# Two score passes of an attention stage issued unit by unit, with the maxima's parts on VectorE

**Profiler page.** How to read it: one execution, slowest core, us unless ns; L and a number is a source line. 1 busy time by engine, 2 the same in 40 slices (tenths; PEclk the granted TensorE clock), 3 DMA queues, 4 the chain that set the end, 5 groups by cost and what they waited for, 6 DMA issues and landing times. The chain is left out here.

```text
span 1074.0 us, 15057 instructions
## 1 busy us (share of the span) xinstructions
PE 785.8 (73%) x4892; PEld 479.4 (45%) x4892; DVE 533.2 (50%) x1198; ACT 421.1 (39%) x934; POOL 424.0 (39%) x679
## 2 busy tenths in 40 slices
PE   2466877887869779779778677787878359999940
PEld 0223433443434434334334333353467348888830
DVE  5214554554545545535553553156467226666645
ACT  1111242434443343434433345263466136666620
POOL 1213234433343343343343223264477724444420
PEclk9666898988988979889889788896979759999975
DMA  6046342443334154153424700251200013333359
GB/s 222 28 80 143 55 83 71 75 75 80 75 60 109 46 113 71 45 109 60 82 63 80 205 4 2 63 172 46 90 23 24 25 48 89 94 90 92 92 170 339
DMA packets 82357, 93.79 MB, mean 87 GB/s; under 512 B 39087, under 2 KB 71000, under 8 KB 79082
## 3 DMA queue, kind: packets, MB, share of 16 engines
q1 hardware_dynamic: 69482, 76.69, 30.8%
q0 software_dynamic: 5504, 11.54, 3.0%
q10 hardware_dynamic: 7296, 4.59, 1.3%
HBM read 61.73 MB, written 30.67 MB: 86 GB/s over the span
## 5 line engine op out<-in xcount | busy, mean ns | idle before, releaser
L659 DVE TENSOR_REDUCE nmax<-s_b 128x1 f32<-128x512 f32 (+3 forms) x512 | 213.8, 478 | 151.9 <-PE s_b L464 151.9
L587 ACT ACTIVATE probs_t<-t_b 128x512 f32<-128x512 f32 (+1 forms) x384 | 172.7, 537 | 188.8 <-issue 127.8
L1377 PE MATMUL ebank<-ew_hi,split 128*128 (+1 forms) x624 | 151.8, 306 | 12.2 <-DVE x L1551 6.4
L477 PE MATMUL t_b<-qs,ks 99*128 99x512 bf16 (+3 forms) x512 | 109.0, 326 | 46.7 <-ACT probs_t L587 32.6
L460 PE MATMUL s_b<-ks,qs 96*128 96x512 bf16 (+3 forms) x512 | 127.9, 324 | 6.2 <-DVE nmax L659 5.9
L1377 PEld LDWEIGHTS ebank<-ew_hi,split 128*128 128x128 f32 (+1 forms) x624 | 108.7, 193 | 29.6 <-issue 19.6
L501 PE MATMUL ot_b<-probs_t,vh 128*32 128x512 f32 (+3 forms) x1024 | 100.5, 543 | 27.8 <-POOL probs_t L418 23.4
L1354 POOL DMA_INDIRECT yr_d<-arena x72 | 69.0, 959 | 98.5 <-DVE arena L1581 96.4
L415 POOL TENSOR_SCALAR_AFFINE_SELECT probs_t<-probs_t 128x384 f32<-128x384 f32 x128 | 66.3, 518 | 88.8 <-ACT probs_t L587 88.8
L464 PE MATMUL s_b<-causal,ident_b 128*128 128x128 bf16 x512 | 100.3, 232 | 0.0
L393 POOL TENSOR_TENSOR arena<-arena,zeros 128x512 bf16<-128x512 f32 x32 | 33.2, 1038 | 161.7 <-DVE arena L699 161.7
(11 more groups left out here) (191 smaller groups left out, 1332.3 us busy)
## 6 DMA issues: line engine op xcount, KB each, us to landing
stack_d<-arena SPq DMA_DIRECT2D x16, 768.0 KB, 4.2
qs<-stack_d SPq DMA_DIRECT2D x96, 128.0 KB, 4.4
arena<-yr_d SPq DMA_DIRECT2D x16, 512.0 KB, 10.2
arena<-in_w_dram SPq DMA_DIRECT2D x9, 704.0 KB, 4.3
ks<-stack_d SPq DMA_DIRECT2D x16, 384.0 KB, 7.8
arena<-disp_d SPq DMA_DIRECT2D x36, 128.0 KB, 2.6
arena<-in_x_t_dram SPq DMA_DIRECT2D x8, 512.0 KB, 5.5
ks<-stack_d SPq DMA_DIRECT2D x16, 256.0 KB, 8.7
```

Of the source, the lines that this page charges most:

```text
L477: last = nc.tensor.matmul(t_b[u][:, at:at + S - kt * P], ks[:, ring(g), g % HALF, kt * P:(kt + 1) * P], qs[:, ring(g), g % HALF, kt * P:S] ...
L587: nc.scalar.activation(probs_t[:, group % 2, g % GH, u * S:u * S + m], t_b[u][:, 0:m], ACT.Exp).then_inc(exp_done, 1)
L659: v.tensor_reduce(nmax[:, g // GH % 2, g % GH * NQ + qt:g % GH * NQ + qt + 1], s_b[u][:, at:at + (qt + 1) * P], AX_X, ALU.max, negate=True ...
L1377: last = nc.tensor.matmul(y_b(n), h(c, m), w[0:m, bass.ds(e, 1), c, :].rearrange("p a n -> p (a n)"), start=c == 0 and i == 0, stop=c == F ...
```

**Old kernel.**

| | before |
|---|---|
| median of 3 runs | 1068.68 us (1065.85 to 1074.32) |
| the profiled execution, its own time | 1075.73 us |
| span of its profile | 1074.0 us |
| TensorE busy in the span | 785.8 us (73%) |
| VectorE busy | 533.2 us (50%) |
| ScalarE busy | 421.1 us (39%) |
| GpSimd busy | 424.0 us (39%) |
| mean granted TensorE clock | 0.857 |

**Reference program.**

```python
dg, db = conditions @ down_gamma, conditions @ down_beta        # one row per sample
w_down = down_project * dg + db                                 # and w_up in the same way
hs = relu(x @ w_down) @ w_up + x
q, k, v = split(layernorm(hs) @ w_qkv.T)                        # 16 heads of 16
sim = where(causal_mask, -big, (q * 16**-0.5) @ k.T)
out = softmax(sim) @ v
x = x + out
```

**Change tried.** The three bf16 parts of a group's turned maxima are all made by VectorE, where GpSimd made the second and third. The turn itself comes one step earlier. The product of the condition column with `modw` reads the column of `condt` where it lies, and the copy to `cond_cur` by GpSimd is gone. TensorE issues unit 0 of the row-major scores of head s, unit 0 of the key-major scores of head s-8, then unit 1 of both, then unit 2 of both. ScalarE copies `ot` behind the exponentials of its step instead of ahead of them, `fold_group` stands behind the projections and the turn, and `normalise` and `add_heads` come one step later.

```diff
     def shift_of(s):
-        q, left = divmod(s - GH - 1, GH)
+        q, left = divmod(s - GH, GH)
...
 # GpSimd
-                    if name == "MD":
-                        if n > 0:
-                            pool.wait_ge(proj_full, proj(n - 1, "MU") + 1)
-                        g.tensor_copy(cond_cur[:], condt[:, n:n + 1]).then_inc(cond_ready, 1)
                     project(n, name)
-                if shift_of(s) is not None:
-                    shift_split(shift_of(s))
                 if 0 <= s - LAG < HEADS:
                     clear_future(s - LAG)
-                if weighed(s - 1) is not None:
-                    add_heads(weighed(s - 1))
+                if weighed(s - 2) is not None:
+                    add_heads(weighed(s - 2))
...
 # TensorE
-                    pe.wait_ge(cond_ready, n + 1)
-                    last = nc.tensor.matmul(proj_b[:, 0:2 * HID], cond_cur[:].broadcast_to([P, P]),
+                    pe.wait_ge(cond_in, 16)
+                    last = nc.tensor.matmul(proj_b[:, 0:2 * HID], condt[:, n:n + 1].broadcast_to([P, P]),
                                             modw[:, 0:2 * HID], start=True, stop=True)
...
             for s in STEPS:
-                if 0 <= s < HEADS:
-                    scores(s)
-                if 0 <= s - LAG < HEADS:
-                    scores_by_key(s - LAG)
-                if weighed(s - 1) is not None:
-                    fold_group(weighed(s - 1))
+                for u in range(3):
+                    if 0 <= s < HEADS:
+                        scores(s, u)
+                    if 0 <= s - LAG < HEADS:
+                        scores_by_key(s - LAG, u)
                 for n, name in at_step[s]:
                     project(n, name)
                 if shift_of(s) is not None:
                     shift_turn(shift_of(s))
+                if weighed(s - 1) is not None:
+                    fold_group(weighed(s - 1))
                 if weighed(s) is not None:
                     weigh_group(weighed(s))
...
 # ScalarE
             for s in STEPS:
+                if 0 <= s - LAG < HEADS:
+                    exponentials(s - LAG)
                 if weighed(s - 1) is not None:
                     act.wait_ge(pv_done, weighed(s - 1) + 1)
                     nc.scalar.activation(ot[:], ot_b[:], ACT.Copy).then_inc(ot_ready, 1)
-                if s > STEPS[0] and shift_of(s - 1) is not None:
+                if shift_of(s - 1) is not None:
                     shift_rows(shift_of(s - 1))
-                if 0 <= s - LAG < HEADS:
-                    exponentials(s - LAG)
...
 # VectorE, shift_split
                 since(dve, shift_in[q % 2], 16 * SHIFT * (q // 2))
-                since(dve, shift_done, q - 1)
                 v.tensor_copy(shift_p[:, q % 2, 0, :], proj_b[0:GH * NQ, 0:P]).then_inc(shift_first, 1)
                 dve.wait_ge(shift_first, q + 1)
                 v.tensor_tensor(shift_r[:, q % 2, :], proj_b[0:GH * NQ, 0:P], shift_p[:, q % 2, 0, :], ALU.subtract
                                 ).then_inc(proj_free, 1)
+                dve.wait_ge(proj_free, proj(q, "SH") + 1)
+                v.tensor_copy(shift_p[:, q % 2, 1, :], shift_r[:, q % 2, :]).then_inc(shift_second, 1)
+                dve.wait_ge(shift_second, q + 1)
+                v.tensor_tensor(shift_p[:, q % 2, 2, :], shift_r[:, q % 2, :], shift_p[:, q % 2, 1, :], ALU.subtract
+                                ).then_inc(shift_done, 1)
...
-                if weighed(s - 1) is not None:
-                    normalise(weighed(s - 1))
+                if weighed(s - 2) is not None:
+                    normalise(weighed(s - 2))
```

More of the change, by code:

```diff
@@ L163, in attention @@
     causal = sb("causal", [P, P], BF16)
-    cond_cur = sb("cond_cur", [P, 1])
     modw = sb("modw", [P, NMOD])
@@ L214, in attention @@
         sem(n) for n in ("made", "ident_ready", "mask_ready", "spare_made"))
-    cond_in, cond_ready, mod_mul, wmod_ready = (
-        sem(n) for n in ("cond_in", "cond_ready", "mod_mul", "wmod_ready"))
+    cond_in, mod_mul, wmod_ready = (sem(n) for n in ("cond_in", "mod_mul", "wmod_ready"))
     proj_full, proj_free = sem("proj_full"), sem("proj_free")
@@ L363, in _ @@
                    channel_multiplier=1).then_inc(spare_made, 1)
-            pool.wait_ge(cond_in, 16)
             pool.wait_ge(consts_in, 4 * 16)
@@ L398, in project @@
                                     ).then_inc(split_done, 1)
[L400 to L406, removed]
             def clear_future(g):
@@ L449, in _, with scores @@
             pe.wait_ge(ones_ready, 1)
-            def scores(g):
+            def scores(g, u):
                 i, h = divmod(g, H)
-                if h % HALF == 0:
+                if h % HALF == 0 and u == 0:
                     pe.wait_ge(stack_in[h // HALF], STACK * (i + 1))
[L456 to L466, removed]
@@ L468, in scores_by_key @@
-            def scores_by_key(g):
-                if g % GH == 0:
+                since(pe, max_ready, 4 * (g - 1) + UNIT_DONE[u])
+                for qt, at in S_UNITS[u]:
+                    nc.tensor.matmul(s_b[u][:, at:at + (qt + 1) * P],
+                                     qs[0:KROWS, ring(g), g % HALF, qt * P:(qt + 1) * P],
+                                     ks[0:KROWS, ring(g), g % HALF, 0:(qt + 1) * P],
+                                     start=True, stop=False)
+                    last = nc.tensor.matmul(s_b[u][:, at + qt * P:at + (qt + 1) * P], ident_b[:], causal[:],
+                                            start=False, stop=True)
@@ L471, in scores_by_key @@
+                last.then_inc(s_full, 1)
+            def scores_by_key(g, u):
+                if g % GH == 0 and u == 0:
                     q = g // GH
                     pe.wait_ge(shift_in[q % 2], 16 * SHIFT * (q // 2 + 1))
[L473 to L480, removed]
+                since(pe, exp_done, 3 * (g - 1) + u + 1)
+                for kt, at in T_UNITS[u]:
+                    last = nc.tensor.matmul(t_b[u][:, at:at + S - kt * P],
+                                            ks[:, ring(g), g % HALF, kt * P:(kt + 1) * P],
+                                            qs[:, ring(g), g % HALF, kt * P:S], start=True, stop=True)
+                last.then_inc(t_full, 1)
@@ L521, in project @@
                 if name == "MD":
-                    pe.wait_ge(cond_ready, n + 1)
-                    last = nc.tensor.matmul(proj_b[:, 0:2 * HID], cond_cur[:].broadcast_to([P, P]),
+                    pe.wait_ge(cond_in, 16)
+                    last = nc.tensor.matmul(proj_b[:, 0:2 * HID], condt[:, n:n + 1].broadcast_to([P, P]),
                                             modw[:, 0:2 * HID], start=True, stop=True)
                 elif name == "MU":
-                    last = nc.tensor.matmul(proj_b[:, 0:2 * D], cond_cur[:].broadcast_to([P, P]),
+                    last = nc.tensor.matmul(proj_b[:, 0:2 * D], condt[:, n:n + 1].broadcast_to([P, P]),
                                             modw[:, 2 * HID:NMOD], start=True, stop=True)
```

**After the run.** Run time went down by 7.5%.

The kernel after takes 992.99 us (median of 4 runs, 983.24 to 994.68) against 1071.5 us before (1065.85 to 1075.35): a ratio of 0.9252, 95% interval 0.9174 to 0.9331, so 78.5 us less. The prediction was 1033 us with 1006 to 1058 as its range; the direction was right, the size less than half of what came.

What follows compares the result with a forecast made beforehand. The prediction took TensorE to set the pace, with only its idle time to win. Terms of 26 + 8 + 6 + 3 = 43 us, taken as 36 because shortened waits partly return elsewhere, gave 1033 us, range 1006 to 1058.

Steps and rivals of the forecast that it cites:

- Only TensorE's idle time can be won: Where the change acts: TensorE, busy 78.01 of 100 us at clock 0.90, sets the pace; only its idle time is winnable.
- The turn's leaving the projection: Turn of the maxima, no longer in steps where a projection always stood ahead: 6 of the listed 14.0 us won.
- the 10.6 us that TensorE waited for the DMA of the parts: TensorE's wait for the DMA of the maxima's parts: starting a step sooner wins 3 of 10.6 us.
- The 32.6 us that the key-major scores waited for exponentials: Key-major scores on TensorE: issue between row-major units, and exponentials ahead of the value copy, give ScalarE room; 8 us won.
- a term of 9 us: Turn of the maxima and DMA of its parts, counted at 6 us and 3 us of TensorE's waits.
- The interleaving and ScalarE's order: Key-major units between row-major ones, exponentials ahead of the value copy: 8 of 32.6 us of waits for exponentials won.
- The column and the cleared probabilities: TensorE's waits on GpSimd, 28.3 and 23.4 us: removing the first brings the second sooner, so half of 51.7, 26 us.
- VectorE's added operations: Two small operations added on VectorE, busy 52.12 of 100 us, fit in its idle half; no time counted.
- The feared way to the slow side: Late exponentials hold interleaved row-major units and VectorE's maxima; 32.6 us doubles, GpSimd waits move: about 1085 us; slower by over 1%: 0.05.

**Why the prediction was wrong.**

**The main cause.** The gain comes from one line: the turn of a group's maxima one step earlier. That line alone, in the kernel before, gives 996.99 us against 1073.2 us, 76 of the 78 us; with the turn alone put back into its old step in the kernel after, it takes 1039.76 us, 47 us more. How it works is seen in one group of the kernel before, in order of time, from the projection ahead of the turn to the exponentials behind it:

```profile
310.64 0.60 ACT L611 ACTIVATE arena<-proj_b 128x512 bf16<-128x512 f32 x1 [1.12 <-PE proj_b L551]
311.27 0.69 DVE L699 SCALAR_TENSOR_TENSOR arena<-proj_b,arena 128x512 f32<-128x512 f32 x1 [1.54 <-ACT arena L611]
...
312.01 0.39 PE L486 MATMUL proj_b<-ident,nmax 128*16 128x128 f32 x2 [1.41 <-DVE arena L699]
312.04 1.04 POOL L393 TENSOR_TENSOR arena<-arena,zeros 128x512 bf16<-128x512 f32 x1 [6.46 <-DVE arena L699]
...
313.13 0.71 PE L477 MATMUL t_b<-qs,ks 99*128 99x512 bf16 x4
313.16 1.16 POOL L397 TENSOR_TENSOR arena<-arena 128x512 bf16<-128x512 f32 x1
...
314.26 0.28 POOL L403 CAST shift_p<-shift_r 16x128 bf16<-16x128 f32 x1
...
314.62 0.42 POOL L405 TENSOR_TENSOR shift_p<-shift_r,shift_p 16x128 bf16<-16x128 f32 x1
...
315.07 1.79 ACTq L628 DMA_DIRECT2D qs<-shift_p  x3
...
316.91 1.36 ACT L587 ACTIVATE probs_t<-t_b 128x512 f32<-128x512 f32 x3 [5.67 <-issue]
...
317.56 1.05 PE L477 MATMUL t_b<-qs,ks 99*128 99x512 bf16 x4 [1.22 <-ACT probs_t L587]
```

The turn (L486) waits 1.41 us for the projection that uses its bank. The parts (L403, L405) wait behind GpSimd's two splits of that projection. ScalarE's program order has the DMA of the parts (L628) ahead of the exponentials. Their scores are all made by 313.84 us, the parts only by 315.04, and the three DMA issues take 1.79 us more; so ScalarE starts the exponentials at 316.91, after 5.67 us without one, of which 3.1 us lie behind the last of the scores. Then TensorE stands 1.22 us for the exponentials. With the turn a step earlier, in the kernel before and nothing else changed, the long value product follows it on TensorE:

```profile
304.71 0.39 PE L486 MATMUL proj_b<-ident,nmax 128*16 128x128 f32 x1 [0.69 <-ACT arena L599]
...
305.11 3.96 PE L501 MATMUL ot_b<-probs_t,vh 128*32 128x512 f32 x29
...
306.57 0.42 POOL L405 TENSOR_TENSOR shift_p<-shift_r,shift_p 16x128 bf16<-16x128 f32 x1
...
309.15 0.60 ACT L635 ACTIVATE ot<-ot_b 128x512 f32<-128x512 f32 x1 [4.50 <-PE ot_b L501]
309.16 1.79 ACTq L628 DMA_DIRECT2D qs<-shift_p  x3
```

The parts are ready at 306.99 us, while TensorE works on the value product, and ScalarE sends them at 309.16 us, behind the copy of `ot`, without a wait of their own. ScalarE's idle time ahead of exponentials, the DMA issues in it, falls from 188.6 to 105.1 us. Of the four steps per sample in which a turn falls, only two now have a projection ahead of it, where all four had one. The Trainium skill says in "Trainium Architecture — The Big Picture", section "Inside one NeuronCore", that each engine has its own instruction stream and the engines meet only through semaphores; by that rule a late semaphore holds all that stands behind it on its engine, and the trace agrees: the exponentials had all their scores at 313.84 us and stood behind the DMA of the parts until 316.91.

**"Only TensorE's idle time can be won" was false.** This is the first step that failed. In the attention stage TensorE's idle time fell by 46.5 us and its busy time by 45.5 us for the same products, as the mean granted clock went from 0.87 to 0.94; the prediction had the clock of 0.90 in view and put its gain at nothing. The two clocks alone make 35 of the 45.5 us (465.1 us times 0.87 over 0.94, an estimate); the other 10 us are not traced to a cause. Even the earlier turn alone took 49.9 us of idle and 28.1 us of busy time from a stage of 598 us, 465.1 us of it busy, as its row shows (by the same estimate, 0.87 to 0.90 makes 16 of the 28.1 us):

```profile
92.00:612.00 520.00, 437.01 (x3119) 245.38 (x3116) 291.37 (x752) 232.06 (x489) 222.23 (x450) 0.90 0.42 86
```

What one stall costs beyond itself is read from the kernel before in short stretches (TensorE's busy time comes second, the clock behind the fifth engine):

```profile
315.00:318.70 3.70, 2.30 (x14) 0.90 (x12) 0.00 (x0) 1.79 (x5) 1.45 (x4) 1.00 0.02 3
318.70:322.70 4.00, 0.00 (x0) 0.00 (x0) 2.28 (x5) 1.32 (x4) 3.04 (x5) 0.56 0.00 0
322.70:326.00 3.30, 3.17 (x15) 2.19 (x16) 1.73 (x4) 0.66 (x2) 1.62 (x4) 0.50 0.94 245
326.00:330.00 4.00, 4.00 (x19) 0.93 (x22) 0.00 (x0) 1.57 (x4) 1.34 (x2) 0.58 0.77 224
330.00:333.00 3.00, 3.00 (x37) 1.87 (x30) 1.66 (x5) 1.53 (x3) 0.82 (x3) 1.00 0.00 0
```

TensorE is idle for one stretch, and the two stretches behind it run at 0.50 and 0.58, at or near 1.2 of 2.4 GHz. A stretch with short gaps only was followed by the same, in a turn's step of the kernel before and the step behind it:

```profile
298.00:302.00 4.00, 2.31 (x18) 1.41 (x18) 2.09 (x6) 2.37 (x6) 1.94 (x5) 1.00 0.02 3
302.00:306.00 4.00, 4.00 (x27) 1.63 (x28) 1.69 (x4) 2.27 (x5) 1.53 (x4) 0.57 1.07 164
```

TensorE was busy for 2.31 of 4 us, with no single gap over 1.38 us, and the next 4 us, fully busy, had a clock of 0.57. The Trainium skill, page "TensorE: Matmul & The Clock Gate", section "HAM oscillation — how this bites in real kernels", puts the loss at half of the time spent at the low clock, so for the 7.3 us from 322.7 to 330 us an estimate of 3.7 us behind a stall of 4.2 us. The rows' own clocks give 3.3 us (half of 3.3 us and 0.42 of 4.0 us), so they agree for this one stall.

**The turn's leaving the projection was mis-sized.** The prediction counted 6 us of the 14.0 us that it had listed for the turn's waits for its bank, and 3 of the 10.6 us that TensorE waited for the DMA of the parts. It looked at TensorE's wait at the turn itself and not at what hangs behind the turn. The bank's waits had two more rows before:

```profile
PE proj_b L486 <- ACT vh L619: 4.8, 7, 0.7
PE proj_b L486 <- ACT arena L601: 4.1, 6, 0.7
```

That makes 22.9 us, and with the earlier turn alone 14.0 us are left, 8.9 us less, since two of the four steps still have a projection ahead of the turn; the wait for the DMA stayed (10.7 us). The big item was elsewhere. The 32.6 us that the key-major scores waited for exponentials were put down to interleaving and ScalarE's order, at 8 us; they hung on the turn, and the earlier turn alone took them from 32.6 to 2.7 us, with ScalarE's program as it was. With its clock, a term of 9 us was really 76.

**That the idle time came out near the sum was luck.** The terms added up to 43 us of idle time, of which 36 were taken, and the stage's idle time fell by 46.5 us; but hardly a term was right. The wait for exponentials fell by 31.9 us where 8 were counted, and waits that nobody counted came: for the copy of `ot` 15.3 us instead of 0.7, and at the value product 9.8 us instead of 0.3 for which the profile names no engine.

**The interleaving and ScalarE's order were credited with a gain they do not have.** With the units in blocks again the kernel after took 996.47 us instead of 992.99, the same within its interval. With ScalarE's old order put back it took 976.95 us, 16 us less than the kernel after, with intervals that just touch: TensorE's 15.3 us of waiting for the copy of `ot` shrink to 0.7 us, and the wait for exponentials grows from 0.7 to 7.3 us only.

**The column and the cleared probabilities: the coupling was wrong, the size roughly right.** The prediction took half of 28.3 and 23.4 us together, 26 us, since it thought the two waits lay on one late GpSimd and would pass from one to the other. Reading the column where it lies, alone in the kernel before, brought 17.5 us (9 to 25 in the interval), and GpSimd's copy put back into the kernel after cost 18 us. The wait for the probabilities did not move when the column's went (23.4 us before and with the column alone), and it is 20.1 us both after and with the earlier turn alone, so it was not fed by the column's. In the kernel before without the copy, part of the 28.3 us turned into waits for the bank (6.7 us) and for the load of `x_t` (11.5 us against 2.8 us before).

**VectorE's added operations cost nothing in all, but they did not simply fit in its idle time.** The parts on VectorE alone, in the kernel before, gave 1062.82 us, 10 us less, and on GpSimd again in the kernel after 983.87 us, not to be told from the kernel after. But with them alone the row-major scores waited longer for VectorE's maxima, 14.5 us instead of 5.9, while the wait for exponentials fell from 32.6 to 15.3 us:

```profile
PE s_b L450 <- DVE nmax L649: 14.5, 27, 1.5
```

With the earlier turn as well, the wait for the maxima is 1.9 us (the kernel before with both, 991.22 us).

**The feared way to the slow side did not come.** Interleaving did not make late exponentials hold the row-major units: TensorE's wait for exponentials is 0.7 us after.

What stays open: how the 76 us divide among the links of the chain. In the kernel after ScalarE sends the parts behind its exponentials, and with the turn put back there the kernel still lost 47 us; so ScalarE's stand can be only one link. In that kernel the turn's wait for its bank (25.8 against 14.0 us) and the late DMA (21.0 against 9.1 us) are others. No run takes one link away by itself. The single gains in the kernel before (76, 17.5 and 10 us for the turn, the column and the parts on VectorE) add up to more than 78 us; the parts overlap, and ScalarE's new order takes about 16 us back.

**What to carry to other kernels.**

Follow a small product to the last engine that needs it before its place in the order is priced: here a turn of 0.39 us, placed behind a projection, held up ScalarE's queue and then TensorE, and the wait list named only the last link, the exponentials. Put such a product just ahead of the longest piece of work that does not need its outcome. And where TensorE's granted clock is below 1 in a stage, price a removed gap at its idle time and again at what the clock gives back: here the busy time fell by 45.5 us beside 46.5 us of idle time in the whole change, and by 28.1 beside 49.9 us with the turn alone.

**What the hardware showed that was not expected.**

- The granted clock fell to 0.57 for 4 us after a stretch in which TensorE was busy for 2.31 of 4 us and never stood longer than 1.38 us at a time; no long stall stood ahead of this fall.
- A stall of 4.2 us was followed by 7.3 us at a clock of 0.50 to 0.58. Yet taking the seven such stalls away in the kernel before gave only 17.5 us in all; part of them turned into other waits.
- ScalarE's three DMA issues for one group took 1.79 us of its queue, so 57 us over 32 groups (an estimate from that row). With the earlier turn they take as long (1.79 us from 309.16 us), and the exponentials behind them start at 311.00 us.
